# Graph attention layer on one core: the start of the first batch reordered, dummy products placed in PE's waits, the last batch finished in groups of tiles

## The chip, the cores and the metric

The kernel runs on one core of a Trainium2 chip. The metric is the device time of one execution in microseconds (us). The kernel before took 169.29 us (median of 3 runs, 169.04 to 169.91). A profiled execution has a time of its own; the changed kernel is timed in the same way.

## The reference

```python
h = relu(layernorm(x))                      # x: 8 batches x 1024 nodes x 128 features
Wh = einsum('bni,oi->bno', h, W)            # W 128 x 128
si, sj = Wh @ a1, Wh @ a2
e = leaky_relu(si[:, :, None] + sj[:, None, :], 0.2)
attention = softmax(where(adj > 0, e, -9e15), axis=-1)   # adj: 8 x 1024 x 1024, int32
out = x + elu(einsum('bij,bjo->bio', attention, Wh))
```

All is float32. The adjacency matrix is the large input: 4 MB a batch.

## The kernel before

**Shape of the work.** A batch has 8 tiles of 128 nodes. Because exp(leaky_relu(s)) is a maximum of two products, the unnormalised attention of source tile jt for all 1024 targets is one VectorE instruction (L464, `edge_weights`): the maximum of a row `g_row` and a scalar per source `q_col`, and then the minimum with `edges`, which is 0 where there is no edge and huge where there is one. TensorE (PE) multiplies these weights by `v`, a source's features scaled by its factor with a one behind them (129 columns); eight sources add up in the PSUM banks `acc0` to `acc2`, which hold 3, 3 and 2 target tiles. A float32 product stands as two matmul records in the trace, a transpose as one. If a score is too large for this form, a flag `unsafe` sends all engines into a general path (L148 to L159), written out for eight tiles inside a loop over batches. Here the flag is 0, and each engine jumps over that code.

**Preparing a batch.** VectorE takes the row statistics (L422, L427), GpSimd the power -1/2 (L231), VectorE normalises tile by tile (L438), PE transposes into `prep0` and `prep1` (L612, `fill_hT`), ScalarE drains with the relu and a row sum into `hT` and `hsum` (L288). PE multiplies by the weights (L623, `fill_wh`) and, at its end, the widened sum of the rows (L627), which ScalarE drains as `tiny_row` (L310, `drain_sum`), a small addend that covers rows with no edge. ScalarE drains the rest (L303), VectorE finds the largest score per partition (L447), PE turns it (L634, `fill_m`), VectorE reduces it (L453, `score_shift`), ScalarE forms the factors `g_col`, `q_col` (L315, L316) and, once the shift is known, `b_col` (L321); GpSimd scales the rows to `v` (L236). PE spreads `g_col` into `g_row` (L641, `fill_g`).

**The adjacency** comes in chunks of two sources (1 MB), double buffered by batch, through SP's queue (L181). ScalarE turns each into `edges` (L327, `mark_edges`). In batch 0 the first chunk comes as two pieces of one source each (L345 and L355 mark them).

**Order.** Every engine has its own list written out by hand, with waits on counters; nothing plans it. In the loop, PE does `fill_hT` of batch n+1, sources 0 and 1 of batch n, `fill_wh` of n+1, sources 2 and 3, `fill_m` of n+1, sources 4 and 5, `fill_g` of n+1, sources 6 and 7 (L696 to L709). VectorE weaves its eight weights with the copies of the batch before (L473), the reciprocal (L479), the preparation of batch n+2 and the elu (L483). GpSimd divides (L242) and adds the input (L248), SP stores (L185).

**The start.** PE waits for the identity, makes 5 dummy products (L681, `warm`), waits for the weights' DMA, multiplies W by the attention vectors (L687), makes 6 more dummies and then prepares batch 0. ScalarE marks source 0 between its two drains of `hT` (L343 to L346). VectorE prepares batch 1 (`row_statistics(1)`, both halves of `normalise(1)`) around `score_maxima(0)` before its first weights (L497 to L503). PE does `fill_hT(1)` before source 0 and needs `fill_m(1)` before source 4.

**The end.** In the last batch, sources 0 to 3 run over all tiles, then each target tile is finished alone with sources 4 to 7, in an order that changes banks (L670 to L677), since VectorE reads a bank while PE writes others. For each tile VectorE adds `tiny_row` (L539), takes the reciprocal (L541), multiplies (L543), ScalarE takes the negative part and its exponential (L383, L385), VectorE closes the elu (L549), GpSimd adds the input (L276), SP stores 64 KB (L210).

## Time and profile before

| what | value |
|---|---|
| median of 3 runs | 169.29 us |
| profiled execution: time / span | 170.28 us / 168.5 us |
| PE busy | 154.3 us (92% of the span) |
| VectorE (DVE) busy | 142.3 us (84%) |
| ScalarE (ACT) busy | 108.1 us (64%) |
| GpSimd (POOL) busy | 63.1 us (37%) |
| moved by DMA | 42.33 MB, mean 251 GB/s |

The span goes from the first to the last instruction; the profiled execution's time is 1.78 us longer than its span. Busy shares are means over three different stretches: the start (to the end of batch 0's products), six equal periods, and the end, so they are read stretch by stretch. Records of one engine overlap a little: consecutive instructions start closer together than one of them lasts.

### The profile page before, as it was taken

The page shows a single profiled execution, that of the slowest core. Times are in us where ns is not written, and L with a number is a line of the kernel's source. Part 1 is how long each engine was busy: PE and PEld are TensorE (multiplying, and loading weights), DVE is VectorE, ACT ScalarE, POOL GpSimd, SP SyncE. Part 2 cuts the span into 40 slices and gives each one's busy share as a digit, 9 for nine tenths or more (in the row PEclk, how much of TensorE's full clock was granted, in tenths as well). Part 3 has the DMA queues.
Part 4 walks back from the last instruction along what each step waited for, and adds up shares of the span by engine and source line. Part 5 has one row for each costly group of instructions (what it writes and reads, how often), then busy time and mean ns, then how long its engine had stood idle before and what let it go on. Part 6 is the DMA issues. An engine that isn't in the chain of part 4 may idle for free.

```text
span 168.5 us, 3361 instructions
## 1 busy us (share of the span) xinstructions
PE 154.3 (92%) x1329; PEld 152.0 (90%) x1329; DVE 142.3 (84%) x264; ACT 108.1 (64%) x161; POOL 63.1 (37%) x50
## 2 busy tenths in 40 slices
PE   5688996999999999999999999999999999999920
PEld 5677996999999999999999999999999999899920
DVE  1756499799998999899989999899989538999980
ACT  3066999955965698486875597459748877050560
POOL 2431330405345164608062524525453116143441
PEclk9999999999999999999999999999999999999995
DMA  5999999999972999099925996299503000300321
GB/s 156 372 427 424 426 416 417 417 418 421 417 319 99 356 428 375 12 309 422 428 89 187 383 424 259 109 350 420 247 0 124 4 0 2 124 4 0 140 82 41
DMA packets 8371, 42.33 MB, mean 251 GB/s; under 512 B 928, under 2 KB 2080, under 8 KB 4384
## 3 DMA queue, kind: packets, MB, share of 16 engines
q1 hardware_dynamic: 8352, 42.08, 62.5%
q8 instruction: 12, 0.20, 0.5%
q14 instruction: 7, 0.06, 0.1%
HBM read 37.88 MB, written 4.19 MB: 250 GB/s over the span
## 4 chain that ended last, share of the span: by engine, by line
PE 71%; DVE 16%; ACT 4%; DMA 2%; issue 2%; SPq 0%; POOLq 0%; POOL 0%
PE acc L646 53%; DVE weights L464 7%; PE prep L623 7%; PE g_row L641 4%; PE prep L612 4%; DMA w_all<-in_params 2%; DVE y L543 2%; PE acc L681 2%; ACT hT L288 1%; DVE xn L438 1%; DVE num L539 1%; ACT edges L327 1%; PE prep L627 1%; DVE hT L549 1%; DVE stats L422 1%
## 5 line engine op out<-in xcount | busy, mean ns | idle before, releaser
L646 PE MATMUL acc<-v,weights 128*128 128x129 f32 x1024 | 119.7, 275 | 0.9 <-DVE weights L464 0.5
L646 PEld LDWEIGHTS acc<-v,weights 128*128 128x128 f32 x1024 | 117.0, 192 | 1.7 <-DVE weights L464 0.7
L464 DVE SCALAR_TENSOR_TENSOR weights<-g_row,q_col,edges 128x1024 f32<-128x1024 f32 x64 | 79.4, 1275 | 7.3 <-PE g_row L641 5.0
L327 ACT ACTIVATE edges<-adj_cols 128x2048 bf16<-128x2048 int32 x31 | 58.8, 1906 | 25.5 <-DVE weights L464 25.5
L236 POOL TENSOR_TENSOR v<-wh,b_col 128x1032 f32<-128x1032 f32 (+2 forms) x9 | 15.4, 1720 | 36.9 <-ACT b_col L321 36.9
L231 POOL TENSOR_TENSOR rstd<-var,neg_half 128x8 f32<-128x8 f32 (+1 forms) x9 | 13.5, 1503 | 40.0 <-DVE var L427 40.0
L438 DVE TENSOR_SCALAR xn<-xs,stats,rstd 128x128 f32<-128x128 f32 x64 | 22.8, 418 | 2.1 <-POOL rstd L231 2.1
L248 POOL TENSOR_TENSOR res<-ey,xs 128x1024 f32<-128x1024 f32 x7 | 16.5, 2356 | 12.8 <-DVE ey L483 12.8
L623 PE MATMUL prep<-w_all,hT 128*128 128x130 f32 x128 | 15.9, 276 | 0.5 <-ACT hT L288 0.5
L623 PEld LDWEIGHTS prep<-w_all,hT 128*128 128x128 f32 x128 | 15.0, 191 | 1.1 <-ACT hT L288 0.7
L242 POOL TENSOR_TENSOR y<-num,rden 128x1024 f32<-128x1024 f32 x7 | 13.3, 1897 | 7.0 <-DVE rden L479 7.0
L422 DVE BATCH_NORM_STATS2 stats<-xs 128x6 f32<-128x256 f32 x32 | 11.3, 414 | 4.0 <-DMA xs<-in_x 4.0
L288 ACT ACTIVATE hT<-prep 128x512 f32<-128x512 f32 x16 | 9.3, 584 | 7.8 <-PE prep L612 7.8
L332 ACT ACTIVATE ey<-y 128x1024 f32<-128x1024 f32 x7 | 7.4, 1058 | 7.0 <-POOL y L242 7.0
L303 ACT ACTIVATE wh<-prep 128x390 f32<-128x390 f32 (+1 forms) x24 | 9.6, 453 | 1.1 <-PE prep L623 0.7
L473 DVE TENSOR_TENSOR num<-acc,tiny_row 128x387 f32<-128x387 f32 (+1 forms) x21 | 10.1, 509 | 0.0
L612 PE MATMUL prep<-ident,xn 128*128 128x128 f32 x64 | 9.2, 291 | 0.0
L483 DVE SCALAR_TENSOR_TENSOR ey<-ey,y 128x1024 f32<-128x1024 f32 x7 | 8.5, 1214 | 0.0
L641 PE MATMUL g_row<-ident,g_col 128*128 128x128 f32 x64 | 8.4, 274 | 0.0
L612 PEld LDWEIGHTS prep<-ident,xn 128*128 128x128 f32 x64 | 8.1, 153 | 0.0
L334 ACT ACTIVATE ey<-ey 128x1024 f32<-128x1024 f32 x7 | 7.4, 1058 | 0.2
L641 PEld LDWEIGHTS g_row<-ident,g_col 128*128 128x128 f32 x64 | 7.1, 137 | 0.1
(46 smaller groups left out, 67.8 us busy)
## 6 DMA issues: line engine op xcount, KB each, us to landing
adj_cols<-in_adj_turned SPq DMA_DIRECT2D x31, 1024.0 KB, 12.6
xs<-in_x SPq DMA_DIRECT2D x7, 512.0 KB, 5.7
out<-res SPq DMA_DIRECT2D x7, 512.0 KB, 3.0
adj_cols<-in_adj_turned SPq DMA_DIRECT2D x2, 512.0 KB, 6.0
xs<-in_x SPq DMA_DIRECT2D x2, 256.0 KB, 2.9
out<-xn SPq DMA_DIRECT2D x8, 64.0 KB, 1.6
w_all<-in_params SPq DMA_DIRECT2D x1, 129.0 KB, 4.1
```

Source lines behind the costliest of these rows:

```text
L231: nc.gpsimd.tensor_tensor(rstd[:, t0:t1], var[:, t0:t1], neg_half[:, t0:t1], ALU.pow).then_inc(rstd_ready, 1)
L236: nc.gpsimd.tensor_tensor(v[:, n % 2, t0:t1], wh[:, n % 2, t0:t1, 2:2 + NW], b_col[:, t0:t1].unsqueeze(2).to_broadcast([P, t1 - t0, NW]), ...
L242: nc.gpsimd.tensor_tensor(tiles(y[:, :]), num[:, :, 0:D], spread(rden[:, :], TILES), ALU.mult).then_inc(y_ready, 1)
L248: nc.gpsimd.tensor_tensor(res[:, :], ey[:, :], xs[:, n], ALU.add).then_inc(res_ready, 1)
L327: nc.scalar.activation(edges[:, 2 * c:2 * c + 2], adj_cols[:, slot], ACT.Relu, scale=LARGE).then_inc(edges_ready, 1)
L422: last = nc.vector.bn_stats(stats[:, par, 2 * q:2 * q + 2].rearrange("p r s -> p (r s)"), pair)
L438: done = nc.vector.tensor_scalar(xn[:, t * D:(t + 1) * D], x_of(n, t, t + 1), stats[:, n % 2, t, 1:2], rstd[:, t:t + 1], ALU.subtract, ALU ...
L464: nc.vector.scalar_tensor_tensor(weights[:, jt], g_row[:, :], q_col[:, n % 2, jt:jt + 1], edges[:, jt], ALU.max, ALU.min).then_inc(weighte ...
L612: last = nc.tensor.transpose(prep[half][:, t * P:(t + 1) * P], xn[:, (half * HT + t) * D:(half * HT + t + 1) * D], ident[:, :])
L623: last = nc.tensor.matmul(bank[:, (t - t0) * UW:(t - t0 + 1) * UW], hT[:, t * P:(t + 1) * P], u[:, :], start=True, stop=True)
L641: last = nc.tensor.transpose(g_row[:, t * P:(t + 1) * P], g_col[:, t:t + 1].to_broadcast([P, P]), ident[:, :])
L646: return nc.tensor.matmul(bank_of(i), weights[:, jt, i * P:(i + 1) * P], v[:, n % 2, jt], start=jt == 0 and i % 3 == 0, stop=jt == TILES - ...
```

## The change

- PE: 10 dummy products ahead of the weights' DMA in place of 5, then 3 in place of 6, 2 between the two halves of `fill_hT(0)`, 4 after `fill_g(0)`. `fill_hT(1)` moves behind source 2 of batch 0, `fill_wh(1)` behind source 3, `fill_m(1)` behind source 4. The sum's product moves from `fill_wh` into `fill_m`, for every batch.
- ScalarE: the whole preparation of batch 0 comes before any marking; source 0 is marked in two halves; chunks 1 to 3 of batch 0 are marked before the preparation of batch 1. `drain_sum` moves behind `exp_shifted` in every batch.
- VectorE: the copy of `u` moves before the second half of `normalise(0)`; source 0 is weighted in two halves, of which the first needs half of `g_row`; `normalise(1)` goes between sources 1, 2 and 3, `normalise(2)` behind source 7. `normalise` changes from a `tensor_scalar` to a `scalar_tensor_tensor`, whose second tensor is the reciprocal deviation spread over 128 columns.
- SP: `x` of batch 1 is asked for ahead of the first adjacency piece, `x` of batch 2 ahead of batch 1's first chunk.
- The last batch: the three copies of batch 6 come before source 2. The target tiles are finished in groups 0-2, 3-5, 6, 7, with tile 7 in a bank of its own (`prep1`). The elu is written as max(y,0) + exp(min(y,0)) - 1 + x: per group VectorE adds, takes the reciprocal and forms the minimum, ScalarE the positive parts and one exponential, VectorE (GpSimd for group 1) adds the input, VectorE closes, and SP stores each group.
- The general path's eight tiles become a loop on VectorE; on the other engines they stay written out.

```diff
+    DRAINS = 4
     LAST = BATCHES - 1
...
 
     adj_t = adj.rearrange("b (t p) j -> b p t j", p=P)
...
                         batch(n)
-                    for t in range(TILES):
-                        if tile:
+                    if tile and looped:
+                        with eng.Fori(0, TILES) as t:
+                            tile(n, n * TILES + t, t)
+                    elif tile:
+                        for t in range(TILES):
                             tile(n, TILES * n + t, t)
...
+        def bank_of(i, n):
+            if n == LAST and i == TILES - 1:
+                return prep[1][:, 0:NW]
             return acc[i // 3][:, (i % 3) * NW:(i % 3 + 1) * NW]
...
             sp.dma_start(tiles(xs[:, 0, HN:N]), x[0, :, HT:TILES]).then_inc(x_loaded[0], 16)
             sp.dma_start(w_all[:, :], params).then_inc(w_loaded, 16)
+            load_x(1)
             sp.dma_start(adj_cols[:, 0, 0:1], adj_turned[0, :, 0:1]).then_inc(adj_head_loaded, 16)
-            load_x(1)
...
-            load_adj(1, 0)
             load_x(2)
-            for c in range(1, CHUNKS):
+            for c in range(CHUNKS):
                 load_adj(1, c)
...
                 if n > 0:
                     residual(n - 1)
-            for k, i in enumerate(LAST_ORDER):
-                cols = slice(i * D, (i + 1) * D)
-                pool.wait_ge(last_elu, k + 1)
-                nc.gpsimd.tensor_tensor(last[:, cols], last_e[:, cols], x_of(LAST, i, i + 1), ALU.add).then_inc(last_res, 1)
+            t0, t1 = LAST_GROUPS[1]
+            cols = slice(t0 * D, t1 * D)
+            pool.wait_ge(last_pos, 2)
...
-                o = (t1 - t0) * UW + 2
+                act.wait_ge(m_ready, n + 1)
...
+            drain_hT(0, 1)
+            widen_hsum(0)
+            for i in range(len(WH_FILLS)):
+                drain_wh(0, i)
+            exp_factors(0)
             act.wait_ge(adj_head_loaded, 16)
-            nc.scalar.activation(edges[:, 0], adj_cols[:, 0, 0], ACT.Relu, scale=LARGE).then_inc(head_marked, 1)
-            drain_hT(0, 1)
-            drain_wh(0, 0)
-            widen_hsum(0)
-            drain_wh(0, 1)
-            drain_wh(0, 2)
-            exp_factors(0)
-            drain_sum(0)
+            for half in range(2):
+                cols = slice(half * HN, (half + 1) * HN)
+                nc.scalar.activation(edges[:, 0, cols], adj_cols[:, 0, 0, cols], ACT.Relu, scale=LARGE
+                                     ).then_inc(head_marked, 1)
             exp_shifted(0)
             act.wait_ge(adj_loaded[0], 16)
             nc.scalar.activation(edges[:, 1], adj_cols[:, 0, 1], ACT.Relu, scale=LARGE).then_inc(edges_ready, 1)
+            mark_edges(0, 1)
+            drain_sum(0)
+            mark_edges(0, 2)
+            mark_edges(0, 3)
             prepare(1)
-            mark_edges(0, 1)
-            mark_edges(0, 2)
             for i in range(len(WH_FILLS)):
                 drain_wh(1, i)
-            drain_sum(1)
-            mark_edges(0, 3)
+            exp_factors(1)
...
                 if n < LAST:
                     exp_shifted(n + 1)
+                    drain_sum(n + 1)
...
-                act.wait_ge(last_neg, k + 1)
-                nc.scalar.activation(last_e[:, cols], last_e[:, cols], ACT.Exp, scale=-1.0).then_inc(last_ey, 1)
+            for k, (t0, t1) in enumerate(LAST_GROUPS):
+                cols = slice(t0 * D, t1 * D)
+                act.wait_ge(last_rden, k + 1)
+                for i in range(t0, t1):
+                    done = nc.scalar.activation(y[:, i * D:(i + 1) * D], num[:, i, 0:D], ACT.Relu,
+                                                scale=rden[:, i:i + 1])
+                done.then_inc(last_pos, 1)
...
-                    done = nc.vector.tensor_scalar(xn[:, t * D:(t + 1) * D], x_of(n, t, t + 1),
-                                                   stats[:, n % 2, t, 1:2], rstd[:, t:t + 1], ALU.subtract, ALU.mult)
+                    done = nc.vector.scalar_tensor_tensor(xn[:, t * D:(t + 1) * D], x_of(n, t, t + 1),
+                                                          stats[:, n % 2, t, 1:2], rstd[:, t:t + 1].to_broadcast([P, D]),
+                                                          ALU.subtract, ALU.mult)
...
+            def first_edge_weights():
+                for half in range(2):
+                    cols = slice(half * HN, (half + 1) * HN)
+                    dve.wait_ge(g_filled if half else g_head_filled, 1)
+                    dve.wait_ge(head_marked, half + 1)
+                    nc.vector.scalar_tensor_tensor(weights[:, 0, cols], g_row[:, cols], q_col[:, 0, 0:1],
+                                                   edges[:, 0, cols], ALU.max, ALU.min
+                                                   ).then_inc(weighted if half else head_weighted, 1)
...
+            dve.wait_ge(a_product, 1)
+            nc.vector.tensor_copy(u[:, 0:2], acc[0][:, 0:2]).then_inc(u_ready, 1)
             dve.wait_ge(rstd_ready, 2)
             normalise(0, 1)
-            dve.wait_ge(a_product, 1)
-            nc.vector.tensor_copy(u[:, 0:2], acc[0][:, 0:2]).then_inc(u_ready, 1)
             row_statistics(1)
+            score_maxima(0)
+            score_shift(0)
+            first_edge_weights()
+            edge_weights(0, 1)
             dve.wait_ge(rstd_ready, 3)
             xn_free(1)
             normalise(1, 0)
-            score_maxima(0)
+            edge_weights(0, 2)
             normalise(1, 1)
-            score_shift(0)
-            for n in range(BATCHES):
+            edge_weights(0, 3)
+            edge_weights(0, 4)
+            row_statistics(2)
+            edge_weights(0, 5)
+            score_maxima(1)
+            edge_weights(0, 6)
+            score_shift(1)
+            edge_weights(0, 7)
+            dve.wait_ge(rstd_ready, 4)
+            xn_free(2)
+            normalise(2, 0)
+            normalise(2, 1)
+            for n in range(1, BATCHES):
                 edge_weights(n, 0)
                 edge_weights(n, 1)
-                if n > 0:
-                    copy_bank(n - 1, 0)
+                copy_bank(n - 1, 0)
+                if n == LAST:
+                    copy_bank(n - 1, 1)
+                    copy_bank(n - 1, 2)
+                    denominators(n - 1)
                 edge_weights(n, 2)
-                if n > 0:
...
+            def average(k):
...
+                nc.vector.tensor_tensor(num[:, t0:t1], src.rearrange("p (t c) -> p t c", c=NW),
+                                        tiny_row[:, LAST % 2:LAST % 2 + 1, :].to_broadcast([P, t1 - t0, NW]),
+                                        ALU.add).then_inc(last_copied, 1)
...
+                nc.vector.reciprocal(rden[:, t0:t1], num[:, t0:t1, D]).then_inc(last_rden, 1)
...
+                nc.vector.scalar_tensor_tensor(tiles(last_e[:, cols]), num[:, t0:t1, 0:D], 0.0,
+                                               spread(rden[:, t0:t1], t1 - t0), ALU.min, ALU.mult).then_inc(last_min, 1)
...
+                nc.vector.tensor_tensor(y[:, cols], y[:, cols], x_of(LAST, t0, t1), ALU.add).then_inc(last_z, 1)
...
+                nc.vector.scalar_tensor_tensor(last[:, cols], last_e[:, cols], -1.0, y[:, cols],
+                                               ALU.add, ALU.add).then_inc(last_out, 1)
...
+            average(0)
+            add_row(0, 1)
+            add_exponential(0, last_z, 1)
+            average(1)
+            average(2)
+            average(3)
+            add_exponential(1, last_z_pool, 1)
+            add_row(2, 3)
+            add_exponential(2, last_z, 2)
+            add_row(3, 4)
+            add_exponential(3, last_z, 3)
...
+            general_path(dve, general_batch, general_tile, looped=True, begin=general_begin)
...
-                if t1 == TILES:
-                    pe.wait_ge(hsum_ready, n + 1)
-                    last = nc.tensor.matmul(bank[:, (t1 - t0) * UW:(t1 - t0 + 1) * UW], hsum_wide[:, :], u[:, :],
-                                            start=True, stop=True)
                 last.then_inc(prep_filled, 1)
 
             def fill_m(n):
+                pe.wait_ge(drained, DRAINS * n + 3)
+                pe.wait_ge(hsum_ready, n + 1)
+                nc.tensor.matmul(prep[2][:, P:P + UW], hsum_wide[:, :], u[:, :], start=True, stop=True)
                 pe.wait_ge(sjmax_ready, n + 1)
-                pe.wait_ge(drained, DRAINS * n + 3)
...
-                for k, i in enumerate(LAST_ORDER):
-                    wait(pe, last_copied, k - len(BANKS) + 1)
-                    for jt in range(LAST_STREAMED, TILES):
-                        if k == 0:
-                            pe.wait_ge(weighted, TILES * LAST + jt + 1)
-                        last = product(LAST, i, jt)
+                for k, (t0, t1) in enumerate(LAST_GROUPS):
+                    for i in range(t0, t1):
+                        for jt in range(LAST_STREAMED, TILES):
+                            if i == 0:
+                                pe.wait_ge(weighted, TILES * LAST + jt + 1)
+                            last = product(LAST, i, jt)
                     last.then_inc(last_summed, 1)
...
             pe.wait_ge(ident_ready, 1)
-            warm(5)
+            warm(10)
             pe.wait_ge(w_loaded, 16)
             nc.tensor.matmul(acc[0][:, 0:2], w_rows[:, :], a_cols[:, :], start=True, stop=True).then_inc(a_product, 1)
-            warm(6)
+            warm(3)
             fill_hT(0, 0)
+            warm(2)
             fill_hT(0, 1)
             pe.wait_ge(u_ready, 1)
             for i in range(len(WH_FILLS)):
                 fill_wh(0, i)
             fill_m(0)
             fill_g(0)
+            warm(4)
             for n in range(LAST):
-                fill_hT(n + 1, 0)
-                fill_hT(n + 1, 1)
+                if n > 0:
+                    fill_hT(n + 1, 0)
+                    fill_hT(n + 1, 1)
                 sum_source(n, 0)
                 sum_source(n, 1)
+                if n == 0:
+                    sum_source(n, 2)
+                    fill_hT(n + 1, 0)
+                    fill_hT(n + 1, 1)
+                    sum_source(n, 3)
                 for i in range(len(WH_FILLS)):
                     fill_wh(n + 1, i)
-                sum_source(n, 2)
-                sum_source(n, 3)
-                fill_m(n + 1)
+                if n > 0:
+                    sum_source(n, 2)
+                    sum_source(n, 3)
+                    fill_m(n + 1)
                 sum_source(n, 4)
+                if n == 0:
+                    fill_m(n + 1)
                 sum_source(n, 5)
                 fill_g(n + 1)
```

## Rows read from the trace of the kernel before

**Rows 1.** Busy time by stretch: us, PE, PEld, DVE, ACT, POOL busy (instructions), clock, DMA, GB/s

```profile
36.50:54.60 18.10, 18.10 (x165) 18.10 (x164) 17.22 (x30) 12.86 (x19) 7.77 (x4) 1.00 0.78 320
```

**Rows 2.** Chain that ended last, in order of time: start us, us, what

```profile
5.85 0.59 PE acc L687 x2
...
11.73 0.59 ACT hT L288 x2
...
14.42 0.17 DVE sjmax L447
...
28.25 0.32 PE prep L634
28.57 3.57 PE acc L646 x32
...
36.66 0.87 PE prep L612 x8
...
127.47 0.87 PE prep L612 x8
```

**Rows 3.** Timeline of the start: start us, us, engine, line, operation

```profile
1.59 2.50 PE L681 MATMUL acc<-ident 128*128 128x128 f32 x10 [1.59 <-POOL ident L256]
...
17.26 3.84 PE L646 MATMUL acc<-v,weights 128*128 128x129 f32 x32 [0.51 <-DVE weights L464]
```

**Rows 4.** Groups by line and shape: busy us, mean ns of one, idle before

```profile
L327 ACT ACTIVATE edges<-adj_cols 128x2048 bf16<-128x2048 int32 x31 | 58.8, 1906 | 25.5 <-DVE weights L464 25.5
L438 DVE TENSOR_SCALAR xn<-xs,stats,rstd 128x128 f32<-128x128 f32 x64 | 22.8, 418 | 2.1 <-POOL rstd L231 2.1
...
L473 DVE TENSOR_TENSOR num<-acc,tiny_row 128x387 f32<-128x387 f32 x14 | 7.8, 555 | 0.0
...
L549 DVE SCALAR_TENSOR_TENSOR hT<-hT,y 128x128 f32<-128x128 f32 x8 | 2.3, 287 | 0.5 <-ACT hT L385 0.5
...
L345 ACT ACTIVATE edges<-adj_cols 128x1024 bf16<-128x1024 int32 x1 | 1.0, 1046 | 0.0
...
L236 POOL TENSOR_TENSOR v<-wh,b_col 128x258 f32<-128x258 f32 x1 | 0.6, 617 | 4.6 <-ACT b_col L321 4.6
```

**Rows 5.** DMA issues at 2.1 us, 2.6 us and 17.2 us: count, KB, us to landing

```profile
adj_cols<-in_adj_turned SPq DMA_DIRECT2D x1, 512.0 KB, 4.9
...
xs<-in_x SPq DMA_DIRECT2D x1, 512.0 KB, 5.7
...
adj_cols<-in_adj_turned SPq DMA_DIRECT2D x1, 1024.0 KB, 16.2
```

**Rows 6.** Timeline of the last batch, as in rows 3

```profile
146.83 14.36 PE L646 MATMUL acc<-v,weights 128*128 128x129 f32 x122 [0.42 <-DVE num L473]
...
147.26 6.00 DVE L464 SCALAR_TENSOR_TENSOR weights<-g_row,q_col,edges 128x1024 f32<-128x1024 f32 x5
...
153.18 1.22 DVE L483 SCALAR_TENSOR_TENSOR ey<-ey,y 128x1024 f32<-128x1024 f32 x1
...
154.47 2.35 POOL L248 TENSOR_TENSOR res<-ey,xs 128x1024 f32<-128x1024 f32 x1 [5.15 <-DVE ey L483]
...
155.24 1.68 DVE L543 TENSOR_SCALAR y<-num,rden 128x128 f32<-128x128 f32 x1
...
164.35 0.45 POOL L276 TENSOR_TENSOR xn<-hT,xs 128x128 f32<-128x128 f32 x1 [0.36 <-DVE hT L549]
```

**Rows 7.** Branches over the general path (L151), and waits at the kernel's end (L45)

```profile
L151 PEldq COMPARE_BRANCH  x1: 3554/3554/3554, 160.9 to 160.9; - x1
...
L151 DVEq COMPARE_BRANCH  x1: 72/72/72, 164.9 to 164.9; - x1
...
L45 DVEq DRAIN  x1: 63/63/63, 168.2 to 168.2; - x1
```

**Rows 8.** Last stores, all eight and the last alone: count, KB, median us to landing

```profile
out<-xn SPq DMA_DIRECT2D x8, 64.0 KB, 1.6
...
out<-xn SPq DMA_DIRECT2D x1, 64.0 KB, 2.7
```

More of the change, by code:

```diff
@@ L146, in wait, with general_path @@
                 eng.wait_ge(semaphore, count)
-        def general_path(eng, batch, tile, end=None):
+        def general_path(eng, batch, tile, end=None, looped=False, begin=None):
             eng.wait_ge(unsafe_ready, 1)
@@ L151, in general_path @@
             with eng.If(chosen):
+                if begin:
+                    begin()
                 with eng.Fori(0, BATCHES) as n:
@@ L609, in fill_hT @@
                 pe.wait_ge(xn_ready, 2 * n + half + 1)
-                wait(pe, drained, DRAINS * (n - 1) + 4 + half)
+                wait(pe, wh_ready if half else drained, n if half else DRAINS * n)
                 for t in range(HT):
@@ L655, in sum_source @@
                 for i in range(TILES):
+                    if n == 0 and jt == 0 and i == HT:
+                        pe.wait_ge(weighted, 1)
                     if jt == 0 and i % 3 == 0:
```

109 lines of the change are left out of this document (57 added, 52 removed).

## The prediction, made before the changed kernel ran

> **What bounds the kernel now.** I read the busy time by stretch first, then the chain of waits in order of time, then the two ends of the timeline, because a mean over the whole span mixes three stages. In the middle, PE is busy for all of 18.10 us of a stretch of 18.10, and VectorE for 17.22 of them [rows 1]. The chain shows the same: batch periods begin at 36.66 and, five batches later, at 127.47, so a period is 90.81 / 5 = 18.16 us, and sixteen products (32 records) take 3.57, 0.223 each [rows 2]. Nothing in the change removes work of PE from a period (the product of the sum only moves), so the middle can't shrink. It leaves the start (until 36.66) and the end (after some 145 us), and the question is what each holds beside PE's work.
>
> At the start PE's first real product begins at 17.26 [rows 3]. From there to 36.66 are 19.4 us for the eight sources (14.29) and the preparation of batch 1 without its transposes (18.16 - 14.29 - 0.87 = 3.0), 17.3 of work: 2.1 us are waits, 1.4 of them ahead of the product at 28.25, which needs VectorE's maximum [rows 2]. The 17.26 themselves are latency: weights' DMA, dummies, transposes, the mark of source 0 between the two drains, fills, maxima, two normalisations, shift.
>
> At the end PE's last records begin at 146.83 and last 14.36 [rows 6], so PE is done at 161.2, yet the last row of output is ready at 164.8 and the span ends at 168.5.
>
> **The dummies and the clock.** The first ten dummy records take 2.50 us, two per product, so they follow one another by some 0.213 us; the eight transposes at 36.66 take 0.87, 0.109 each [rows 2, 3]. The first is the level of 1.2 GHz, the second that of 2.4. PE stood idle for 1.75 us before 5.85 [rows 2, 3], and the transposes of batch 0 were still slow. With ten products instead of five, twenty records fill 1.59 to about 6.0 and reach past the DMA, which landed at 5.8. The weights' product then comes at 6.0 instead of 5.85 (0.15 lost), and PE works without a gap from 1.59 on. Before, products had run on from 5.85 when the level rose, behind those transposes; now they run on from 1.59, 4 us earlier, and I take the faster level from about 7.4; bounds are 5.8 and 10. Three dummies (six records) end at 7.6, four transposes at 8.2, two more dummies and four transposes at 9.1. `hT`'s second drain starts at 9.1 instead of 11.73 [rows 2]. The mark (L345, 1.05 [rows 4]) that sat in front of it is gone from there: of the 2.6 us gained, 0.95 is that mark and the rest is clock and fewer dummies.
>
> From the second drain to the maximum at 14.42 are 2.69 us [rows 2]. The same drains and fills remain, less the product of the sum (0.24) between fill and drain: 2.4, so scores are ready at 11.5 instead of 14.4.
>
> **From the scores to the first product.** Before, 2.84 us (14.42 to 17.26), with two normalised tiles and more ahead of the shift. After: the factors to 11.85; two half marks at an estimated 0.62 each from 1.05 for 1024 and 1.91 for 2048 columns [rows 4], overlapping, to 12.9; `b_col` to 13.2 (0.3); `v` for two sources 0.62 [rows 4] and handoffs to 13.86. Half the weights of source 0 are ready at about 13.2, so splitting them gains nothing beyond `v` (0 to 0.3). The four dummies end just as `v` comes; unless the clock would fall in that pause, they are worth nothing, at most 0.2 lost. The first product starts at 13.9, 3.4 earlier.
>
> **Batch 0.** PE's 18.16 us would then end at 32.0. Suppliers, each at its pace: source 1's mark lies behind `b_col`, 13.05 to 14.1, its weights 14.1 to 15.4, needed at 15.65. Then four normalised tiles and source 2, 16.15 to 17.4, needed at 17.43: no slack. Source 3 is ready at 19.4, needed at 20.1, since the transposes stand before it. ScalarE's three marks at 1.9 end at about 19.9 and the drains for batch 1 at 21.2, before PE's fills at 21.9. The maximum for `fill_m(1)` (about 24.6) comes before PE gets there (25.5). So the 2.1 us of waits go, and I leave 0.2 for slips. The period of batch 1 begins at 36.66 - 4.3 = 32.4.
>
> Two covers are thin. VectorE finishes `normalise(2)` only at 29.0 to 29.2, after `g_row` is there, so its copy of the second bank ends within 0.1 us of PE's need. And the transfers: chunk 0 of batch 2 is issued at 17.2 and lands 16.2 later, at 33.4 [rows 5]; the DMA engines are full until then, so an earlier wish changes nothing. ScalarE's mark (1.9) ends at 35.3 and the drain follows to 36.6, while PE asks for it at 32.4 + 0.87 + 3.57 = 36.8. With 0.3 us more of gain this would be the bound: it caps the gain of the start near 4.7. The swap on SP brings `x` of batch 1 to 7.1 (the old landing of the piece ahead of it, 2.1 + 4.9) and that piece to 8.3 (2.6 + 5.7) [rows 5], needed at 11.8: no cost. `x` of batch 2 one slot earlier only helps VectorE.
>
> **Edits at nothing.** The sum's product in `fill_m` costs PE what it cost in `fill_wh`; its drain behind `exp_shifted` puts 0.3 us ahead of a mark that ScalarE, idle for a third of a period [rows 1], has time for, and PE waits for it only a period later. The copy of `u` delays the second half of `normalise(0)` by 0.15 us, to 7.7, under the dummies, which end PE's turn only at 8.6 before those transposes; without dummies it would cost the 0.15. GpSimd loses seven adds of 128 columns at the end.
>
> **The new form of `normalise`.** A `scalar_tensor_tensor` of 128 columns lasts 0.287, against a mean of 0.418 [rows 4], which holds one long tile per batch. Some 0.4 us per batch go from VectorE, beside PE's work: 0 on the time. Bounds for the middle: 0, and +6 where VectorE lost over 1 us a period (below).
>
> The Trainium skill ("SBUF — State Buffer", "Who interferes with whom") says that a VectorE instruction with two SBUF inputs waits for a GpSimd instruction that reads SBUF, as the two-port forms do. This case's row for the two-port form agrees: L543 takes 1.68 where GpSimd's add runs from 154.47 to 156.8 [rows 6]. By the rule the new form keeps that wait; without it VectorE would gain about 1 us more per period, under PE's cover either way. The sum is unchanged but in the end's small steps.
>
> **The end.** `copy_bank` 1 and 2 ahead of source 2 end PE's pause before 146.83 (0.6 with the start of the record run), and the tile pauses of `last_copied` go (0.3): PE ends at 160.3 instead of 161.2 on the old scale. Source 7's weights come at 153.5 (the run from 147.26 ends at 153.3 [rows 6], and starts 0.2 later behind three more steps) just as PE wants them (145.6 + 7.15 + 0.7). Groups are summed at 155.7, 158.4, 159.2, 160.2 (twelve products are 2.68). VectorE is free at 154.9 and idle until 155.7. Group 1: copy 0.56 [rows 4], reciprocal 0.2, minimum of 384 columns 0.55 (between 0.287 for 128 [rows 4] and 1.22 for 1024 [rows 6]), to 159.75. ScalarE's three positive parts end at 160.0, and GpSimd's add of 384 columns, between 0.45 for 128 and 2.35 for 1024 [rows 6], takes 1.0, to 161.1. It overlaps group 2's minimum, an instruction with two SBUF tensors, which I let wait to 160.9. After it on VectorE: the rest of group 3 (three steps), the close of group 1 (0.55), four steps of 128 columns; seven small steps at 0.27 make 1.9, so the last row is ready at 163.3; 162.6 if nothing waits. Before it was 164.8 [rows 6]: 1.5 gained.
>
> **Behind the last row.** The last of the eight stores landed 2.7 us after its issue, the median is 1.6 [rows 8]; from 164.84 that is 167.5. VectorE, however, whose branch over the general path began at 164.9, reaches its final wait only at 168.2, and this ends the kernel; PE's branch takes 3.55 us [rows 7]. VectorE's general code is eight times a tile; as a loop it is about an eighth, shorter than ScalarE's unrolled one. I let VectorE's 3.3 us vanish, which alone yields 0.3, since the store is then last. The store's 1.1 us of excess I take as shared DMA engines fetching code, and give back half: 0.5 (0 to 1.1). The start of the end's last stretch, from landing to end, stays 0.65.
>
> The Trainium skill ("Runtime: NRT & Kernel Launch", "Instruction fetch mechanics") says that a taken branch whose target lies outside the fetched window must wait for a fetch by DMA. The two rows of L151 and L45 are what this would look like. By the rule the loop's short jump costs nothing; were the target still outside, the end would be the rival below.
>
> **The sum.** Span: 168.5 - 4.3 (start) - 1.5 (last row) - 0.8 (behind it) = 161.9, and with the 1.78 us that lie around the span 163.7 against 170.28. The profiled execution is 1.0 above the median of 169.29; on that scale 162.7.
>
> **Rivals.**
> 1. *VectorE's branch still fetches* (0.12). Its last step at 163.3 - 4.3 = 159.0, 0.9 to the branch, 3.3 through it, 0.3 to the end: span 163.5, median 164.3. For it: the branch's cost is seen [rows 7], the code's place is not. Against: the shorter body.
> 2. *The clock or a slip at the start* (0.22). If the slower level lasts to 10, the second drain begins at 10.6, 1.5 later; or a source of batch 0 comes late, since source 2 has no slack. The start then gives 2.5 to 3: median 164.0 to 164.5.
> 3. *VectorE becomes the bound* (0.03), slower than before. It has 18.16 - 17.22 = 0.94 us per period [rows 1]. If the spread operand made a tile cost over 0.418 + 0.94 / 8 = 0.54, VectorE would set the period; to eat up the 6.6 us in six periods it takes 2.0 us per period, 0.67 per tile. The nearest row of the form says 0.287, so this needs GpSimd's reads to hold up several tiles each time. It would give 170 or more.
> 4. *The start does not move* (0.03): the transfers or an unseen wait hold batch 1 where it was. Only the end's 2.3 remain: 167.0, faster still.
> 5. *Everything clears* (0.15): an earlier clock, start 4.7 (the cap by the transfers), no wait for GpSimd, the last store undisturbed: median 161.1.
>
> My forecast has 0.45. The range that holds the time 8 times in 10, 161.0 to 164.8, takes in rivals 1, 2 and 5. Faster by over 0.5% (0.85 us, about what a measurement of this kernel tells from no change) 0.95, within it 0.02, slower 0.03.
>
> **What would show it.** The first product of batch 0 at 13.9 and slow records only until about 7.4; the drain of `hT`'s second half at 9.1; the transposes of batch 2 at 32.4; periods of 18.16 after that, with VectorE's idle time before L464 moved; PE without a pause after its last `g_row`; the last closing step about 8 us before the old end less 2.3; VectorE's final wait ahead of SP's. The prediction is wrong if a period is longer than 18.2, if marks wait for transfers for more than half a us, or if VectorE still ends the kernel.

## The result and the profile after

The changed kernel takes 167.3 us (median of 4 runs, 167.09 to 167.83) against 169.43 for the kernel before on the same chip: ratio 0.985, 95% interval 0.981 to 0.989 (the two medians alone give 0.987, inside it). The forecast was 162.7, in a range of 161.0 to 164.8. The direction was right, the size was not: by the medians about a third of the forecast gain arrived. The profiled execution, the slowest of the four, took 167.83 us with a span of 166.0, against 170.28 and 168.5 before.

First the chain of waits of the changed kernel, in order of time (start us, us, what), to lay beside [rows 2]:

```profile
11.85 0.18 DVE sjmax L462
...
14.25 5.78 PE acc L713 x48
...
53.32 0.87 PE prep L678 x8
```

The maximum has moved from 14.42 to 11.85, and PE's first real product from 17.26 [rows 3] to 14.25. But the transposes of batch 3 begin at 53.32, where before they began one period behind 36.66, at 54.82. A lead of 3 us at the first product had become 1.5 by then. The timeline between shows where it went (start us, us, engine, line, operation, and in brackets the idle time before and what ended it):

```profile
28.03 3.84 DVE L452 SCALAR_TENSOR_TENSOR xn<-xs,stats,rstd 128x128 f32<-128x128 f32 x8
...
29.12 2.07 POOL L246 TENSOR_TENSOR v<-wh,b_col 128x1032 f32<-128x1032 f32 x1 [4.52 <-ACT b_col L330]
...
31.79 2.47 DVE L479 SCALAR_TENSOR_TENSOR weights<-g_row,q_col,edges 128x1024 f32<-128x1024 f32 x2
...
32.73 1.04 PE L678 MATMUL prep<-ident,xn 128*128 128x128 f32 x8
34.17 0.55 DVE L497 TENSOR_TENSOR num<-acc,tiny_row 128x387 f32<-128x387 f32 x1
...
34.87 0.91 PE L713 MATMUL acc<-v,weights 128*128 128x129 f32 x6 [1.10 <-DVE num L497]
...
36.44 3.17 PE L713 MATMUL acc<-v,weights 128*128 128x129 f32 x26 [0.66 <-DVE num L497]
```

The same eight tiles by themselves (count, ns of the shortest, the median and the longest, first and last start):

```profile
L452 DVE SCALAR_TENSOR_TENSOR xn<-xs,stats,rstd x8: 340/346/2002, 28.0 to 31.5; 128x128 f32<-128x128 f32 x8
```

The eight tiles of `normalise(2)` take 3.84 us, while four of them elsewhere take 1.13: GpSimd's `v` of batch 1 starts at 29.12, and the tile that starts at 29.34 is the one of 2.00 us and lasts until 31.3. The weights of batch 1, for which `g_row` was ready at 29.3, start at 31.79; the copies of batch 0's banks stand behind them, and PE, which needs those banks, pauses twice, for the first and the second bank.

At the end, the last steps of the timeline:

```profile
157.41 0.56 DVE L585 TENSOR_TENSOR num<-acc,tiny_row 128x387 f32<-128x387 f32 x1
...
157.71 1.06 PE L713 MATMUL prep<-v,weights 128*128 128x129 f32 x8
...
159.27 1.07 POOL L286 TENSOR_TENSOR y<-y,xs 128x384 f32<-128x384 f32 x1 [3.73 <-ACT y L395]
...
159.92 0.57 DVE L591 SCALAR_TENSOR_TENSOR hT<-num,rden 128x128 f32<-128x128 f32 x1
...
161.91 0.29 DVE L605 SCALAR_TENSOR_TENSOR xn<-hT,y 128x128 f32<-128x128 f32 x1
```

PE's last group ends at 158.8 and the last row is ready at 162.2. In between, VectorE's instruction at 159.92 (the minimum of tile 7) takes 0.57 where its twin for tile 6, at 159.20, takes 0.29: GpSimd's add of 384 columns runs until 160.3.

The branches over the general path (L153) and the waits at the kernel's end (L45); a row gives durations in ns and the first and the last start:

```profile
L153 PEldq COMPARE_BRANCH  x1: 3737/3737/3737, 157.9 to 157.9; - x1
...
L45 POOLq EVENT_SEMAPHORE  x2: 17/17/17, 165.4 to 165.9; - x2
...
L45 DVEq DRAIN  x1: 63/63/63, 163.4 to 163.4; - x1
```

The last store, among the DMA issues of the same kernel (KB, us from issue to landing):

```profile
out<-xn SPq DMA_DIRECT2D x1, 64.0 KB, 2.9
```

The ledger from these rows, on the profiled spans: the transposes of batch 2 begin at 32.73 instead of 36.50 in the same view of the kernel before (3.77 gained); by batch 3, 2.27 of that is lost; the last row of output is ready at 162.2 instead of 164.8 (2.6 gained in all, so 1.1 in the last batch); from there to the end are 3.8 us instead of 3.7 (0.1 lost). 3.77 - 2.27 + 1.1 - 0.1 = 2.5, the difference of the spans.

### The profile page after: what moved, and what is told of

Read it like the earlier page. It is cut to its first block, busy times and chain, and to the rows that moved or that the text cites. A ratio compares the mean times of both kernels' runs of the same rounds, so it can differ in the third digit from the quotient of the medians.

```text
span 166.0 us, 3376 instructions
## 1 busy us (share of the span) xinstructions
PE 154.9 (93%) x1345; PEld 153.4 (92%) x1345; DVE 143.1 (86%) x252; ACT 108.1 (65%) x158; POOL 60.7 (37%) x43
## 4 chain that ended last, share of the span: by engine, by line
PE 85%; DVE 9%; ACT 1%; issue 1%; POOL 0%; DVEq 0%; POOLq 0%
PE acc L713 63%; PE prep L689 9%; PE acc L753 4%; PE g_row L705 4%; PE prep L678 4%; DVE weights L479 3%; DVE xn L452 2%; DVE xn L605 1%; PE prep L696 1%; DVE num L585 1%; DVE hT L591 1%; PE prep L698 1%; DVE y L598 1%; ACT y L395 1%; DVE num L497 1%
## 5 line engine op out<-in xcount | busy, mean ns | idle before, releaser
L713 PEld LDWEIGHTS acc<-v,weights 128*128 128x128 f32 x1008 | 115.5, 192 | 2.6 <-DVE weights L479 1.5
L479 DVE SCALAR_TENSOR_TENSOR weights<-g_row,q_col,edges 128x1024 f32<-128x1024 f32 x63 | 78.2, 1275 | 3.9 <-PE g_row L705 3.8
L452 DVE SCALAR_TENSOR_TENSOR xn<-xs,stats,rstd 128x128 f32<-128x128 f32 x64 | 25.1, 454 | 0.3 <-POOL rstd L241 0.3
L689 PE MATMUL prep<-w_all,hT 128*128 128x130 f32 x128 | 15.8, 276 | 0.0
L753 PE MATMUL acc<-ident 128*128 128x128 f32 x38 | 7.9, 382 | 1.6 <-POOL ident L266 1.6
L753 PEld LDWEIGHTS acc<-ident 128*128 128x128 f32 x38 | 7.2, 287 | 1.6 <-POOL ident L266 1.6
L678 PE MATMUL prep<-ident,xn 128*128 128x128 f32 x64 | 8.5, 273 | 0.0
L395 ACT ACTIVATE y<-num,rden 128x128 f32<-128x128 f32 x8 | 2.7, 391 | 7.8 <-DVE rden L589 7.8
```

The source lines that it names most:

```text
L452: done = nc.vector.scalar_tensor_tensor(xn[:, t * D:(t + 1) * D], x_of(n, t, t + 1), stats[:, n % 2, t, 1:2], rstd[:, t:t + 1].to_broadcas ...
L479: nc.vector.scalar_tensor_tensor(weights[:, jt], g_row[:, :], q_col[:, n % 2, jt:jt + 1], edges[:, jt], ALU.max, ALU.min).then_inc(weighte ...
L678: last = nc.tensor.transpose(prep[half][:, t * P:(t + 1) * P], xn[:, (half * HT + t) * D:(half * HT + t + 1) * D], ident[:, :])
L689: last = nc.tensor.matmul(bank[:, (t - t0) * UW:(t - t0 + 1) * UW], hT[:, t * P:(t + 1) * P], u[:, :], start=True, stop=True)
L713: return nc.tensor.matmul(bank_of(i, n), weights[:, jt, i * P:(i + 1) * P], v[:, n % 2, jt], start=jt == 0 and (i % 3 == 0 or alone), stop ...
L753: last = nc.tensor.matmul(acc[1][:, 0:P], ident[:, :], ident[:, :], start=True, stop=True)
```

## The experiments

Each is compared with the kernel before on the same chip. The median of that kernel lay between 169.4 and 170.6 us from chip to chip, so the ratios are compared, not the times. The changed kernel itself was timed on one chip alone, so what an edit of it is worth rests on its ratio there, 0.985 (0.981 to 0.989), and on the traces.

One stretch leaves out how the start and the end went: that from the transposes of batch 2 to those of batch 3. It took 18.32 us in the kernel before and 20.59 in the changed kernel (32.73 to 53.32), so batch 1 loses 2.27. For the runs below, from their own profiles:

| run | from the transposes of batch 2 to those of batch 3 | lost against 18.32 |
|---|---|---|
| changed kernel | 20.59 us | 2.27 |
| `e4_tensor_scalar` | 20.63 us | 2.31 |
| `e2_weave` | 19.22 us | 0.90 |
| `e1_v_late` | 18.94 us | 0.62 |
| `e7_combined` | 18.35 us | 0.03 |

**What holds batch 1: GpSimd's read, or the order alone?** Two edits of the changed kernel keep its order or its GpSimd, one each. `e1_v_late` moves only when GpSimd forms `v` of batch 1 (ScalarE's list):

```diff
                 if n < LAST:
+                    if n == 0:
+                        mark_edges(n + 1, 2)
                     exp_shifted(n + 1)
                     drain_sum(n + 1)
-                    mark_edges(n + 1, 2)
+                    if n > 0:
+                        mark_edges(n + 1, 2)
                     mark_edges(n + 1, 3)
```

> Changed kernel, with one move on ScalarE: in batch 1 alone, exp_shifted and drain_sum come behind the mark of chunk 2, so that GpSimd forms v of batch 1 some 2 us later (about 31.2 instead of 29.1) and no longer beside normalise(2). Theory A (GpSimd's read holds up one tile of normalise): the tile that took 2.00 us falls to 0.35, the first weights of batch 1 start at 30.2 instead of 31.8, PE's two pauses in batch 1 (1.8 us in sum) shrink to under 0.3, the transposes of batch 3 begin 1.7 to 2.3 us earlier, and the time is about 165.3. Theory B (eight tiles in a row in front of the weights are too late by themselves): the pauses stay over 1.2 us, time within 0.5 of 167.3. Slower only if v itself comes late: PE asks for it at 33.6.

Measured: ratio 0.9732 (0.9706 to 0.9759), 165.78 us. Its timeline, and the last line from its chain of waits:

```profile
27.58 2.18 DVE L455 SCALAR_TENSOR_TENSOR xn<-xs,stats,rstd 128x128 f32<-128x128 f32 x8
29.68 2.48 DVE L482 SCALAR_TENSOR_TENSOR weights<-g_row,q_col,edges 128x1024 f32<-128x1024 f32 x2
...
34.33 3.17 PE L716 MATMUL acc<-v,weights 128*128 128x129 f32 x26 [0.34 <-DVE num L500]
...
30.48 1.91 POOL L246 TENSOR_TENSOR v<-wh,b_col 128x1032 f32<-128x1032 f32 x1 [6.32 <-ACT b_col L330]
```

```profile
51.22 0.87 PE prep L681 x8
```

The same eight instructions in the same place take 2.18 us instead of 3.84, and one pause of 0.34 is left of two that came to 1.76. Batch 1 loses 0.62 us instead of 2.27: 1.65 less, the 1.66 us by which the long tile was long. Theory A holds for these 1.65. The other 0.62 belong to the order, as in theory B but smaller: PE still waits for the copy of the second bank, though no read of GpSimd holds up VectorE. The pause had been expected under 0.3, and the time at 165.3. The second edit moves VectorE's instructions instead:

```diff
             normalise(2, 0)
-            normalise(2, 1)
             for n in range(1, BATCHES):
                 edge_weights(n, 0)
                 edge_weights(n, 1)
+                if n == 1:
+                    normalise(2, 1)
```

> Changed kernel, with the second half of normalise(2) moved on VectorE behind sources 0 and 1 of batch 1. GpSimd's v stays where it was. Theory A (lock): the moved half runs after v's end (31.2), no tile is over 0.4 us, the first weights start with g_row at about 29.3, copy of bank 0 ends at 33.2, copy of bank 1 at 34.9 where PE asks at 34.3: one pause of 0.6 is left; gain 1.5 to 1.8, time 165.6. Theory B (order): the same gain, since here both causes are taken away; what this run adds is that the pauses follow VectorE's order, not PE's or ScalarE's. A rival that neither lock nor order but the transfers hold batch 1 (chunk 0 of batch 2 lands at 32.6) would leave the time at 167.3.

Measured: ratio 0.9743 (0.9714 to 0.9772), 165.84 us.

```profile
28.54 1.91 POOL L246 TENSOR_TENSOR v<-wh,b_col 128x1032 f32<-128x1032 f32 x1 [4.52 <-ACT b_col L330]
...
28.77 2.48 DVE L479 SCALAR_TENSOR_TENSOR weights<-g_row,q_col,edges 128x1024 f32<-128x1024 f32 x2 [0.20 <-PE g_row L706]
```

`v` runs from 28.54 to 30.45, beside weights that read one tensor of SBUF (`edges`; `g_row` lies in PSUM), and two of these take 2.48 us as elsewhere; PE is left with a pause of 0.63 for the second bank. The transfers did not hold batch 1. As its expectation says, this run alone does not tell theory A from B.

**The form of `normalise`.** `e4_tensor_scalar` puts back `tensor_scalar` and changes nothing else.

```diff
-  done = nc.vector.scalar_tensor_tensor(xn[...], x_of(n, t, t + 1), stats[...],
-                                        rstd[:, t:t + 1].to_broadcast([P, D]), ALU.subtract, ALU.mult)
+  done = nc.vector.tensor_scalar(xn[...], x_of(n, t, t + 1), stats[...], rstd[:, t:t + 1],
+                                 ALU.subtract, ALU.mult)
```

> Changed kernel, with normalise back in its old form, tensor_scalar. Both forms wait for GpSimd's reads, so the long tile in batch 1 stays at about 2 us and the long tile of each period at 1.36 to 1.43; tiles start 0.257 apart instead of 0.265. Time within 0.3 of 167.3. A theory that the new form brought the lock would give 165.5 here.

Measured: ratio 0.9875 (0.9833 to 0.9916), which cannot be told from the changed kernel's 0.985. The long group is as long:

```profile
27.52 3.88 DVE L452 TENSOR_SCALAR xn<-xs,stats,rstd 128x128 f32<-128x128 f32 x8
```

So the new form neither brought the wait nor took it away: a `tensor_scalar` that runs beside GpSimd's read waits as well.

**The dummies.** `e5_old_dummies` is the changed kernel with the old ones:

```diff
-            warm(10)
+            warm(5)
...
-            warm(3)
+            warm(6)
             fill_hT(0, 0)
-            warm(2)
             fill_hT(0, 1)
...
-            warm(4)
```

> Changed kernel with the dummy products as before: 5 ahead of the weights' DMA, 6 behind it, none between the halves of fill_hT(0) and none behind fill_g(0). Theory E (the dummies matter by bringing PE's clock to 2.4 GHz earlier and by being fewer behind the DMA): transposes of batch 0 at the 1.2 GHz spacing again, hT's second drain at about 10.8 instead of 9.3, first product of batch 0 at 15.3 to 15.8 instead of 14.25. Because batch 1 waits for VectorE and GpSimd afterwards, part of it could be hidden: time 168.0 to 168.8 against 167.3. Theory F (the order alone made the gain): first product within 0.3 of 14.25 and the same time.

Measured: ratio 0.9959 (0.9925 to 0.9994), against 0.985 to 0.987 for the changed kernel. The dummies are worth about 1% of the time, 1.5 to 1.8 us; the ends of the two intervals would allow 0.6 to 3 us. On the scale of the result's chip, 0.9959 is 168.7 us, within the 168.0 to 168.8 expected.

```profile
5.67 2.91 PE L753 MATMUL acc<-ident 128*128 128x128 f32 x12
8.37 1.51 PE L678 MATMUL prep<-ident,xn 128*128 128x128 f32 x8
...
15.17 4.99 PE L713 MATMUL acc<-v,weights 128*128 128x129 f32 x41 [0.93 <-POOL v L246]
```

The eight transposes of batch 0 take 1.51 us here, against 1.04 for the eight of batch 2 in the changed kernel, all at the 2.4 GHz level: the first five start 0.213 us apart, the last three 0.11. The first product comes at 15.17, just outside the 15.3 to 15.8 expected. That is 0.92 later than in the changed kernel's profile and about 1.5 later than in most other runs with the new dummies (below); the weights had landed 0.3 us earlier here, which hides a part. The run puts two things back at once, the later rise of the clock and six dummies instead of three between the weights' product and the first transposes, and does not say what each is worth. PE's 0.93 us of pause before the first product did not slow the products after it, so the four dummies behind `fill_g` have no visible worth; they were not tried alone.

**The end: whose code fetch counts?** `e3_pe_loop` loops the general path on PE as well, one argument:

```diff
-            general_path(pe, general_batch, general_tile)
+            general_path(pe, general_batch, general_tile, looped=True)
```

> Changed kernel, with the general path's eight tiles looped on PE too. Theory C (PE's instruction fetch delays the last stores): PE's branch falls from 3.7 us to well under 1, no 16 KB code packet falls behind the last store, whose landing comes 1.6 us after its issue instead of 2.9: time 1.0 to 1.4 lower, about 166.1. Theory D (two small stores in a row are slow by themselves, or VectorE's own fetch does it): landing stays at 2.9, time 167.3, even if PE's branch is short.

Measured: ratio 0.9796 (0.9755 to 0.9837), 166.63 us; the span is 164.8. Up to the last row its trace is that of the changed kernel, and then:

```profile
L153 PEldq COMPARE_BRANCH  x1: 353/353/353, 157.9 to 157.9; - x1
```

```profile
out<-xn SPq DMA_DIRECT2D x1, 64.0 KB, 1.6
```

PE's branch falls from 3.74 us to 0.35 and the last store lands 1.6 us after its issue instead of 2.9. In the changed kernel 15 of the 16 parts of that store had landed by 163.8 and the last at 165.15; a 16 KB packet of code had taken 1.27 us from 162.6, and with the loop on PE this packet is gone. The trace bears out theory C, and the span is 1.2 us shorter. The time does so less clearly: the expected 1.0 to 1.4 us are 0.9 by the ratios, and the two intervals overlap.

`e6_unrolled` takes the loop away from VectorE in the changed kernel:

```diff
-            general_path(dve, general_batch, general_tile, looped=True, begin=general_begin)
+            general_path(dve, general_batch, general_tile, begin=general_begin)
```

> Changed kernel with the general path of VectorE written out for eight tiles again. VectorE's branch at 162.9 takes 3.3 us as in the kernel before, so that VectorE comes last to the kernel's end at 166.2: time 0.6 to 0.9 over 167.3. If its code fetch also meets the last store, nothing more, since the store is not last then. A theory that the loop does nothing here would give 167.3.

Measured: ratio 0.9896 (0.9868 to 0.9924). That is 0.8 us over the changed kernel by the ratios, as expected, but the intervals overlap, so the cost is not resolved. In its profile VectorE's branch is at 162.2 and its final wait 2.9 us later, at 165.1, just ahead of SP's at 165.2:

```profile
L45 DVEq DRAIN  x1: 65/65/65, 165.1 to 165.1; - x1
L45 SPq DRAIN  x1: 7/7/7, 165.2 to 165.2; - x1
```

VectorE, expected to come last, did not: the last store landed 3.3 us after its issue and SP came behind. In four of the runs with VectorE's loop and PE's code unrolled (`e1_v_late`, `e2_weave`, `e4_tensor_scalar`, `e5_old_dummies`) it landed 2.7 to 3.1 us after its issue, so this trace neither shows a cost of VectorE's unrolled code through the store nor excludes one of some tenths. Both engines were looped on the kernel before (`e10_before_loops`; the tile's row of `xs` is then addressed by the loop's register):

```diff
-            general_path(dve, general_batch, general_tile)
+            general_path(dve, general_batch, general_tile, looped=True, begin=general_begin)
...
-            general_path(pe, general_batch, general_tile)
+            general_path(pe, general_batch, general_tile, looped=True)
```

> Kernel before, with the general path's tiles looped on VectorE and on PE and nothing else. If the code fetches explain the end, VectorE's final wait comes 0.6 us after its branch (164.9 + 0.6) instead of 3.3, the last store lands 1.6 us after its issue instead of 2.7, and the span ends at 167.1 to 167.3 instead of 168.5: 1.1 to 1.4 us faster. Without PE's part (the changed kernel's edit alone) the store would still land at 167.5 and give 0.3. If the loops are worth nothing, 169.3.

Measured: ratio 0.9916 (0.9882 to 0.9949), 1.4 us of 170.57. VectorE's final wait is at 164.5, 0.6 behind its branch, the store lands in 1.7 us, and the last issue, at 163.87, is 2.4 us from the end of the span at 166.3, where in the kernel before it was 3.7 us from the end. The span itself is no measure, since the weights landed 0.9 us earlier in that execution. The run does not part the two loops. In the kernel before, VectorE's final wait, at 168.2 [rows 7], came behind SP's at 167.9, so PE's loop alone should not have shortened it; that was not run.

**A version that beats both.** `e7_combined` takes e1, e3 and, in batch 1, all three copies ahead of source 2:

```diff
-                if n == LAST:
+                if n in (1, LAST):
                     copy_bank(n - 1, 1)
                     copy_bank(n - 1, 2)
                     denominators(n - 1)
                 edge_weights(n, 2)
-                if n < LAST:
+                if 1 < n < LAST:
```

> Changed kernel with three edits: v of batch 1 formed behind the mark of chunk 2 (as e1_v_late), the general path looped on PE too (as e3_pe_loop), and in batch 1 the three copies of batch 0's banks ahead of source 2's weights. e1 left one pause of PE of 0.34 for the second bank's copy, which the third edit takes. If the gains add up: 2.0 + 0.9 + 0.3 less than the changed kernel, ratio to the kernel before about 0.966. If the last stores meet another fetch at the new time, 0.9 less of it.

Measured: ratio 0.966 (0.9631 to 0.969), 163.91 us: the gains add up as expected. PE runs through batch 1:

```profile
32.13 1.04 PE L681 MATMUL prep<-ident,xn 128*128 128x128 f32 x8
33.01 3.74 PE L716 MATMUL acc<-v,weights 128*128 128x129 f32 x32
36.58 1.95 PE L692 MATMUL prep<-w_all,hT 128*128 128x130 f32 x16
```

`e8_merged_close` closes tiles 6 and 7 together:

```diff
-            add_row(2, 3)
-            add_exponential(2, last_z, 2)
-            add_row(3, 4)
-            add_exponential(3, last_z, 3)
+            both = slice(6 * D, 8 * D)
+            dve.wait_ge(last_pos, 4)
+            nc.vector.tensor_tensor(y[:, both], y[:, both], x_of(LAST, 6, 8), ALU.add).then_inc(last_z, 1)
+            dve.wait_ge(last_exp, 4)
+            dve.wait_ge(last_z, 2)
+            nc.vector.scalar_tensor_tensor(last[:, both], last_e[:, both], -1.0, y[:, both],
+                                           ALU.add, ALU.add).then_inc(last_out, 1)
```

> As e7_combined, and at the end tiles 6 and 7, still averaged one by one, are closed together: one addition of x and one closing step of 256 columns on VectorE and one store of 128 KB in place of two of each. Two steps of about 0.29 us with their handoffs go, two others grow by 0.13: last row 0.5 us earlier, ratio 0.003 under e7. If the larger store lands later (192 KB took 1.9 us, 64 KB 1.6), 0.15 of it comes back.

Measured: ratio 0.9631 (0.9606 to 0.9655), 163.56 us; the step of 0.003 is the expected one. The two intervals overlap, but both kernels ran on the same chip, and each of the five times here (163.50 to 163.63) is below each of `e7_combined` (163.71 to 164.41). Last, the gap of 0.44 us between GpSimd's two final steps:

```diff
             nc.gpsimd.tensor_tensor(y[:, cols], y[:, cols], x_of(LAST, t0, t1), ALU.add).then_inc(last_z_pool, 1)
+            for i in range(16):
+                nc.gpsimd.memset(pad[:, i:i + 1], 0.0)
```

> As e8_merged_close, with 16 small memsets of a spare tile behind GpSimd's last addition, where it has some 5 us to spare. In every form of the changed kernel GpSimd's two steps of the final meeting stand 0.44 us apart, in the kernel before 0.08. Theory G (GpSimd's next page of code arrives only then, and the seven additions fewer put it there): the distance falls to 0.08 and the time by 0.35. Theory H (it is how the end goes when SP is last instead of VectorE): the distance stays 0.44 and the time 163.6.

Measured: ratio 0.9578 (0.9547 to 0.9609), 163.4 us, the lowest ratio of all. The final steps of GpSimd, first of e8, then of e9:

```profile
L46 POOLq EVENT_SEMAPHORE  x2: 17/17/17, 161.2 to 161.6; - x2
```

```profile
L46 POOLq EVENT_SEMAPHORE  x2: 17/17/17, 161.3 to 161.4; - x2
```

The gap has shrunk to 0.08 us, as in the kernel before, so it depended on what GpSimd had executed before its end. That a boundary between pages of its code is what lies there is the reading of theory G; the runs show the dependence, not the boundary. What it is worth is less clear. From SP's final wait to the end of the span it is 0.5 us in e8 and 0.2 in e9, near the 0.35 expected. The ratio fell by 0.005, 0.9 us, but the two kernels ran on different chips, their times differ by 0.16 us, and the intervals (0.9606 to 0.9655 and 0.9547 to 0.9609) just overlap.

## Why the prediction was wrong

**The step that failed** is the thin cover of batch 1. The prediction said that VectorE finishes `normalise(2)` at 29.0 to 29.2 and that the second bank's copy ends within 0.1 us of PE's need. VectorE finished at 31.9, and the stretch of batch 1 lost 2.27 us. Two things were wrong in it:

- One of the eight tiles took 2.00 us instead of 0.35, because GpSimd had started `v` of batch 1 at 29.12: 1.66 us that the sum put at nothing. `e1_v_late` moves `v` and gives 1.65 of the 2.27 back.
- Without these 1.66 us VectorE would have finished at 30.2, still 1.0 later than the prediction had it. The cover was too thin by itself: `e1_v_late` still loses 0.62 us to the copy of the second bank, and `e7_combined`, which makes this copy earlier, loses 0.03.

The Trainium skill ("SBUF — State Buffer", "Who interferes with whom") says that a VectorE instruction with two SBUF inputs contends with a GpSimd instruction that reads SBUF. The trace agrees, 2.00 us beside `v` and 0.35 away from it. The prediction had this rule but applied it to the middle periods, where PE covers the wait, and to the end. Rival 3 had the mechanism and priced it per period; it was one occurrence, at the seam between the written-out batch 0 and the loop. The question that was missing: when does ScalarE release GpSimd's next read (here `b_col`, at 28.75), and what does VectorE run then?

**The bound of the middle**: right. From the transposes of batch 3 on the periods are 18.16 us, and PE's work in a period did not change. The new form of `normalise` gave VectorE nothing, where 0.4 us per batch was forecast: it is busy for 17.45 us of 18.20, against 17.22 of 18.10 [rows 1]. This cost nothing, since PE sets the period.

**The clock and the dummies**: right in mechanism, 0.4 off in this execution. PE's records stand 0.213 us apart until 7.73 and 0.109 apart from 7.86, so the 2.4 GHz level came at 7.8, where 7.4 was taken. The transposes still ran at it, and `hT`'s second drain started at 9.27, not 9.1.

**From the drain to the first product**: the scores came at 11.85 instead of 11.5. Of the 0.35, 0.17 are the later drain; the rest is the segment, where the widening of the sum (0.49) now stands ahead of all three drains. The handoffs behind were as worked out (2.4), and the product came at 14.25 instead of 13.9.

**Batch 0**: the forecast was 4.3 us gained at the transposes of batch 2, measured 3.77. Of the 0.5 between, 0.35 are the later first product and the rest are slips within batch 0. This half a microsecond belongs to the execution more than to the kernel. Eight other runs have the same start, and in seven of them (all but `e3_pe_loop`) the first product came at 13.6 to 13.8 and the transposes of batch 2 at 32.1 to 32.3, 4.2 to 4.4 us earlier than before. The records of `e1_v_late` stand at the 2.4 GHz spacing from 6.9, those of `e7_combined` from 6.6. What sets the moment of the rise from one execution to the next, no run shows.

**The end**: 0.4 too good. PE ended its last group at 158.8, on the old scale 160.3 as worked out. Three terms behind it were off. VectorE began on group 1 at 157.4, where by the sum it was free when PE was done with that group, at 157.0; the close of group 0, which waits for three positive parts on ScalarE, stood before it. The wait for GpSimd was 0.3 (at the minimum of tile 7), where the sum gave 0.7 to one of tile 6. The close's last four steps of 128 columns took 1.28 us (160.92 to 162.20), 0.32 each instead of the 0.27 that the sum used.

**Behind the last row**: the mechanism of VectorE's branch held (0.6 us from branch to final wait instead of 3.3), and rival 1 fell. The size was wrong, 0.8 forecast, -0.1 measured. The 0.5 given back for the store did not come: `e3_pe_loop` shows that the fetch that delays it is PE's, whose general path stayed written out and whose 3.7 us branch moved earlier together with the store. The Trainium skill ("Runtime: NRT & Kernel Launch", "Instruction fetch mechanics") says that a taken branch to a target outside the fetched window must wait for a fetch by DMA. The traces agree for both engines: PE's branch takes 3.74 us, looped 0.35, and VectorE goes from its branch to its final wait in 3.3 us, looped in 0.6. The prediction had named the rule for VectorE and not asked which engine's packet the store met. And GpSimd's final steps stand 0.44 us apart instead of 0.08, 0.36 that no term held.

**Together**, on the profiled spans: 6.6 us forecast, 2.5 measured; 2.3 of the missing 4.1 are lost in batch 1, 0.9 lie behind the last row, 0.5 in the start, 0.4 in the end.

## What to carry to other kernels

Where an order written by hand is changed at a seam, lay the lists of VectorE and GpSimd beside each other there: here a GpSimd operation that reads SBUF held up a VectorE instruction with two SBUF inputs by 1.66 us, and 1.65 of it reached PE, since a copy that PE waits for stood behind. The end of a kernel has two more things that a profile by line hides: the code fetch of every engine that jumps over unused code, and the packets that such a fetch puts ahead of the last store. Looping code that is not executed was worth 0.8% to the kernel before; what the loop costs when the code is executed, no run shows.

## What the hardware showed that was not expected

- The spread `scalar_tensor_tensor` of 128 columns and the `tensor_scalar` it replaced follow one another at nearly the same distance: eight of the new in a row take 2.18 us in `e1_v_late`, 0.262 apart, and four of the old take 1.11 us in the kernel before, 0.257 apart. The 0.287 of L549 against the 0.418 of L438 [rows 4] was no sign of a gain.
- A 16 KB code packet took 1.27 us, and one sixteenth of a 64 KB store landed 1.35 us behind the other fifteen; without the packet all sixteen landed together. That packet and sixteenth share one DMA engine is inferred from this.
- Sixteen idle memsets on GpSimd brought its two final steps from 0.44 us to 0.08 apart.
- The 2.4 GHz level came at 7.8 us in one execution and at 6.6 in another with the same start, and moved the first product from 14.25 to 13.66.
